# Attention by pair and side: one plain value buffer shared with the residual, filled by one PSUM copy

## The diff under test

Samples are ordered by pair and side everywhere. The block-diagonal `v_bd` and `res` become one buffer `v_res` of 4 x 8 x 33 elements per partition and step, in which each head of values and of residual has 32 elements and a 33rd that is set to one once. A single copy of 128x1024 fills it. The residual addition reads it with a stride of 33. An attend matmul now takes one sample: 40 rows, those of its side, and 33 columns, twice as many matmuls as before. The scores keep their number and sizes; within a group of heads the side now alternates inside the pair. The clears of `v_bd` are gone.

```diff
-        v_bd = sb("v_bd", [P, VB, STACKS, HEADS, MEMBERS, VW])
-        res = sb("res", [P, RB, PAIRS * OUT])
+        v_res = sb("v_res", [P, RB, PAIRS, 2 * HEADS, VW])
...
-                pool.tensor_tensor(y_sum[:, n % 3], res[:, n % RB], y_att[:, n % 2], ALU.add).then_inc(sum_ready, 1)
+                pool.tensor_tensor(y_sum[:, n % 3].rearrange("f (i h d) -> f i h d", i=PAIRS, h=HEADS), v_res[:, n % RB, :, HEADS:2 * HEADS, 0:DIM],
+                                   y_att[:, n % 2].rearrange("f (i h d) -> f i h d", i=PAIRS, h=HEADS), ALU.add).then_inc(sum_ready, 1)
...
-            for buf in range(VB):
-                pool.memset(v_bd[:, buf].rearrange("k a h m v -> k (a h m v)"), 0.0).then_inc(v_cleared, 1)
-                if buf == 0:
-                    low_part(1)
+            low_part(1)
+            pool.memset(v_res[:].rearrange("k b i h v -> k (b i h) v")[:, :, DIM:VW], 1.0).then_inc(ones_set, 1)
...
-                if n >= VB:
-                    act.wait_ge(o_made, 2 * (n - VB + 1))
-                for side in range(SIDES):
-                    for m in range(MEMBERS):
-                        nc.scalar.copy(v_bd[HALF * m:HALF * (m + 1), n % VB, side::SIDES, :, m, 0:DIM],
-                                       vr_bank[HALF * side:HALF * (side + 1), m::MEMBERS, 0:OUT].rearrange("k j (h d) -> k j h d", d=DIM)).then_inc(v_ready, 1)
                 if n >= RB:
+                    act.wait_ge(o_made, 2 * (n - RB + 1))
                     act.wait_ge(sum_ready, n - RB + 1)
-                nc.scalar.copy(res[:, n % RB].rearrange("f (i c) -> f i c", c=OUT), vr_bank[:, :, OUT:2 * OUT]).then_inc(r_ready, 1)
+                nc.scalar.copy(v_res[:, n % RB].rearrange("k i h v -> k (i h) v")[:, :, 0:DIM],
+                               vr_bank[:].rearrange("k i (h d) -> k (i h) d", d=DIM)).then_inc(vr_ready, 1)
...
-                for pair in range(HEADS // 2):
-                    for m in range(MEMBERS):
...
-                        for stack in range(STACKS):
-                            b = SIDES * (MEMBERS * (stack // SIDES) + m) + stack % SIDES
+                for heads in range(HEADS // 2):
...
+                    for i in range(PAIRS):
+                        for side in range(SIDES):
+                            tokens_of = slice(FIELDS * (SIDES * i + side), FIELDS * (SIDES * i + side + 1))
                             for t in range(2):
-                                mm = nc.tensor.matmul(s_buf[n % 2][HALF * m:HALF * m + FIELDS, t, at:at + FIELDS],
-                                                      kT[rows, n % 2, FIELDS * b:FIELDS * (b + 1)],
-                                                      qT[rows, n % 2, FIELDS * b:FIELDS * (b + 1)],
-                                                      start=(pair == 0 and stack == 0), stop=False, skip_group_check=True)
+                                mm = nc.tensor.matmul(s_buf[n % 2][HALF * side:HALF * side + FIELDS, t, at:at + FIELDS],
+                                                      kT[rows, n % 2, tokens_of], qT[rows, n % 2, tokens_of],
+                                                      start=(heads == 0 and i == 0), stop=False, skip_group_check=True)
...
-                    for h in range(HEADS):
+                    for a in range(2 * HEADS):
+                        i, h = 2 * j + a // HEADS, a % HEADS
+                        at = FIELDS * (PAIRS * (h // 2) + i)
                         for side in range(SIDES):
-                            at = FIELDS * (STACKS * (h // 2) + SIDES * j + side)
-                            mm = nc.tensor.matmul(o_bank[HALF * side:HALF * side + FIELDS, j, 0:8 * VW].rearrange("f (m h v) -> f m h v", m=MEMBERS, h=HEADS)[:, :, h],
-                                                  pT[:, n % 2, h % 2, at:at + FIELDS],
-                                                  v_bd[:, n % VB, SIDES * j + side, h],
-                                                  start=True, stop=True, skip_group_check=True)
+                            rows = slice(HALF * side, HALF * side + FIELDS)
+                            mm = nc.tensor.matmul(o_bank[rows, j, VW * a:VW * (a + 1)], pT[rows, n % 2, h % 2, at:at + FIELDS],
+                                                  v_res[rows, n % RB, i, h], start=True, stop=True, skip_group_check=True)
```

More of the change, by code:

```diff
@@ L20 @@
 GROUP = 8
-PAIRS, SIDES, MEMBERS, STACKS = 4, 2, 2, 4
+PAIRS, SIDES = 4, 2
 TOK = GROUP * FIELDS
@@ L26 @@
 SCORES = HEADS * FIELDS
-BLOCKS = GROUP * SCORES // (MEMBERS * QUAD)
+BLOCKS = GROUP * SCORES // (SIDES * QUAD)
 VW = DIM + 1
@@ L34 @@
 BIAS_HIGH, BIAS_LOW = HALF, HALF + QUAD
-C_PICK, C_REAL, C_MEMBER, C_ALL = 0, QUAD, QUAD + 1, QUAD + 1 + MEMBERS
-XB, VB, RB, YB = 4, 3, 4, 4
+C_PICK, C_SIDE, C_ALL = 0, QUAD, QUAD + SIDES
+XB, RB, YB = 4, 4, 4
 def chunks_of(steps):
@@ L112, in attention_kernel @@
         x_cleared = sem("x_cleared")
-        v_cleared = sem("v_cleared")
-        sums_set = sem("sums_set")
+        ones_set = sem("ones_set")
         bias_made = sem("bias_made")
@@ L129, in attention_kernel @@
         vr_made = sem("vr_made")
-        r_ready = sem("r_ready")
-        v_ready = sem("v_ready")
+        vr_ready = sem("vr_ready")
         m_parted = sem("m_parted")
@@ L149, in attention_kernel @@
         GROUPS = STEPS + LAG_STORE
-        V_PARTS = SIDES * MEMBERS
         LAST = STEPS - 1
@@ L218, in add_residual @@
                 pool.wait_ge(att_ready, 2 * (n + 1))
-                pool.wait_ge(r_ready, n + 1)
+                pool.wait_ge(vr_ready, n + 1)
                 if n >= 3:
                     pool.wait_ge(y_ready, n - 2)
-                pool.tensor_tensor(y_sum[:, n % 3], res[:, n % RB], y_att[:, n % 2], ALU.add).then_inc(sum_ready, 1)
+                pool.tensor_tensor(y_sum[:, n % 3].rearrange("f (i h d) -> f i h d", i=PAIRS, h=HEADS), v_res[:, n % RB, :, HEADS:2 * HEADS, 0:DIM],
+                                   y_att[:, n % 2].rearrange("f (i h d) -> f i h d", i=PAIRS, h=HEADS), ALU.add).then_inc(sum_ready, 1)
             pool.memset(x_high[:, :, PAD:PAD + REST].bitcast(F32), 0.0).then_inc(x_cleared, 1)
@@ L322, in _ @@
                     queries(n)
[L323 to L326, removed]
-                    for m in range(MEMBERS):
-                        rows = slice(HALF * m, HALF * (m + 1))
-                        nc.scalar.copy(v_bd[rows, n, :, :, m, DIM],
-                                       consts[rows, C_REAL:C_REAL + 1].unsqueeze(2).to_broadcast([HALF, STACKS, HEADS])).then_inc(sums_set, 1)
                 if n - LAG_SCORES == LAST:
@@ L384, in set_up_late @@
                 nc.vector.tensor_copy(ident[:], consts[:, C_PICK:C_PICK + QUAD]).then_inc(picks_ready, 1)
-                for member in range(MEMBERS):
-                    nc.vector.tensor_copy(pick[:, HALF * member:HALF * member + FIELDS],
-                                          consts[:, C_MEMBER + member:C_MEMBER + member + 1].to_broadcast([P, FIELDS])).then_inc(picks_ready, 1)
+                for side in range(SIDES):
+                    nc.vector.tensor_copy(pick[:, HALF * side:HALF * side + FIELDS],
+                                          consts[:, C_SIDE + side:C_SIDE + side + 1].to_broadcast([P, FIELDS])).then_inc(picks_ready, 1)
             def keys(n):
@@ L429, in normalise @@
                         dve.wait_ge(att_ready, 2 * n + j + 1)
-                        dve.wait_ge(r_ready, n + 1)
+                        dve.wait_ge(vr_ready, n + 1)
                         dve.wait_ge(y_ready, n - 2)
-                        nc.vector.tensor_tensor(y_sum[:, n % 3, half(j)], res[:, n % RB, half(j)], y_att[:, n % 2, half(j)],
-                                                ALU.add).then_inc(last_sum_ready, 1)
+                        nc.vector.tensor_tensor(y_sum[:, n % 3, half(j)].rearrange("f (i h d) -> f i h d", i=2, h=HEADS),
+                                                v_res[:, n % RB, 2 * j:2 * j + 2, HEADS:2 * HEADS, 0:DIM],
+                                                y_att[:, n % 2, half(j)].rearrange("f (i h d) -> f i h d", i=2, h=HEADS), ALU.add).then_inc(last_sum_ready, 1)
             for n in range(GROUPS):
@@ L489, in scores @@
                 pe.wait_ge(k_ready, n + 1)
-                for pair in range(HEADS // 2):
-                    for m in range(MEMBERS):
-                        if pair == 1:
-                            pe.wait_ge(first_heads_made, MEMBERS * n + m + 1)
-                        for stack in range(STACKS):
-                            b = SIDES * (MEMBERS * (stack // SIDES) + m) + stack % SIDES
-                            for t in range(2):
-                                rows = slice(DIM * (2 * pair + t), DIM * (2 * pair + t + 1))
-                                at = FIELDS * (STACKS * pair + stack)
-                                mm = nc.tensor.matmul(s_buf[n % 2][HALF * m:HALF * m + FIELDS, t, at:at + FIELDS],
```

(33 more changed lines are left out.)

## The program it belongs to

```python
q = (einsum('bfe,oe->bfo', x, Wq) + bq).reshape(B, F, H, D)
k = (einsum('bfe,oe->bfo', x, Wk) + bk).reshape(B, F, H, D)
v = (einsum('bfe,oe->bfo', x, Wv) + bv).reshape(B, F, H, D)
att = softmax(einsum('bfhd,bghd->bhfg', q, k) / sqrt(64), axis=-1)
out = einsum('bhfg,bghd->bfhd', att, v).reshape(B, F, H * D)
y = relu(out + einsum('bfe,oe->bfo', x, Wr) + br)
```

## Baseline

| | |
|---|---|
| Time, median of 3 runs | 160.04 us (158.96 to 161.25) |
| Profiled execution | 159.57 us |
| Its span, slowest core | 157.8 us (others 154.1 to 157.3) |
| TensorE matmuls (PE) busy | 143.9 us, 91% |
| Weight loads (PEld) busy | 127.9 us, 81% |
| ScalarE (ACT) busy | 132.5 us, 84% |
| GpSimd (POOL) busy | 117.1 us, 74% |
| VectorE (DVE) busy | 111.3 us, 71% |

### Profiler output for the unedited kernel

The page is one execution under the profiler, slowest core; times in us unless marked ns, Lnnn a source line. Parts: engine busy times, 40 slices in busy tenths (PEclk is TensorE's granted clock), DMA queues, the critical chain, the costliest instruction groups (busy, mean ns, idle before and its releaser), DMA issues.

```text
span 157.8 us, 8536 instructions; the slowest of 8 cores (154.1 to 157.8 us)
## 1 busy us (share of the span) xinstructions
PE 143.9 (91%) x3531; PEld 127.9 (81%) x3531; DVE 111.3 (71%) x368; ACT 132.5 (84%) x363; POOL 117.1 (74%) x119
## 2 busy tenths in 40 slices
PE   7489879999999999999999999999899999997840
PEld 2178768999999999999989999999699999996730
DVE  4566645877777777777778877777677777776761
ACT  3318864899999999999989999999789999997681
POOL 7764555588888888888877888888867888857750
PEclk9969987999999999999999999999999999999997
DMA  2999930001111111111010011111111111001123
GB/s 61 256 295 348 347 144 0 8 4 46 44 46 46 46 46 46 48 44 46 24 62 26 30 40 46 48 46 44 46 41 48 44 48 37 32 33 41 48 100 110
DMA packets 4471, 11.48 MB, mean 73 GB/s; under 512 B 912, under 2 KB 1168, under 8 KB 4176
## 3 DMA queue, kind: packets, MB, share of 16 engines
q1 hardware_dynamic: 4432, 10.93, 21.0%
HBM read 5.69 MB, written 5.24 MB: 69 GB/s over the span
## 4 chain that ended last, share of the span: by engine, by line
PE 77%; ACT 9%; issue 4%; DVE 3%; DMA 3%; POOL 2%; SPq 0%; ACTq 0%; DVEq 0%; POOLq 0%
PE s_buf L500 21%; PE o_bank L544 19%; PE vr_bank L456 19%; PE o_bank L456 10%; PE s_buf L523 7%; ACT v_bd L273 3%; DMA w_raw<-w_in 3%; ACT pT L297 2%; ACT res L278 1%; ACT y_rows L305 1%; POOL m_diag L214 1%; POOL y_sum L223 1%; DVE w_high L368 1%; DVE s_buf L398 1%; DVE y_att L424 1%
## 5 line engine op out<-in xcount | busy, mean ns | idle before, releaser
L214 POOL TENSOR_TENSOR m_diag<-m_split,ident 128x640 bf16<-128x640 bf16 x32 | 43.9, 1372 | 29.1 <-DVE m_split L413 27.4
L273 ACT COPY v_bd<-vr_bank 64x256 f32<-64x256 f32 x128 | 47.6, 372 | 4.0 <-PE vr_bank L456 1.6
L398 DVE TRANSPOSE_TENSOR_REDUCE s_buf<-s_buf 128x20 f32<-128x640 f32 x32 | 27.7, 865 | 22.2 <-PE s_buf L500 22.1
L500 PEld LDWEIGHTS s_buf<-qT,kT 32*40 32x40 f32 x2048 | 36.6, 115 | 8.2 <-issue 6.8
L500 PE MATMUL s_buf<-qT,kT 32*40 32x40 f32 x2048 | 40.5, 205 | 1.8 <-issue 0.9
L223 POOL TENSOR_TENSOR y_sum<-res,y_att 128x512 f32<-128x512 f32 x31 | 39.7, 1280 | 2.5 <-DVE y_att L424 0.3
L544 PE MATMUL o_bank<-v_bd,pT 128*40 128x66 f32 x1024 | 37.2, 225 | 2.1 <-ACT pT L297 0.9
L456 PE MATMUL vr_bank<-w_first,x_high 128*128 128x256 f32 x128 | 36.3, 315 | 0.9 <-ACT res L278 0.9
L544 PEld LDWEIGHTS o_bank<-v_bd,pT 128*40 128x40 f32 x1024 | 31.9, 118 | 4.5 <-issue 2.1
L456 PE MATMUL vr_bank<-w_second,x_low 128*128 128x256 f32 x128 | 32.9, 288 | 0.0
L424 DVE TENSOR_TENSOR y_att<-o_bank,r_sum 128x256 f32<-128x256 f32 x64 | 27.2, 425 | 4.3
(11 more groups left out here) (43 smaller groups left out, 113.1 us busy)
## 6 DMA issues: line engine op xcount, KB each, us to landing
y<-y_rows SPq DMA_DIRECT2D x64, 80.0 KB
x_raw<-xT_in SPq DMA_DIRECT2D x1, 2560.0 KB, 18.6
x_raw<-xT_in SPq DMA_DIRECT2D x1, 1280.0 KB, 11.2
x_raw<-xT_in SPq DMA_DIRECT2D x1, 640.0 KB, 8.1
x_raw<-xT_in SPq DMA_DIRECT2D x2, 160.0 KB, 4.8
x_raw<-xT_in SPq DMA_DIRECT2D x1, 320.0 KB, 5.5
w_raw<-w_in SPq DMA_DIRECT2D x1, 256.0 KB, 4.9
bias_raw<-bias_in SPq DMA_DIRECT2D x1, 160.0 KB, 3.2
```

Source lines behind the costliest of these rows:

```text
L214: pool.tensor_tensor(m_diag[:], m_split[:, n % 2].unsqueeze(2).to_broadcast([P, BLOCKS, QUAD]), ident[:].unsqueeze(1).to_broadcast([P, BLO ...
L273: nc.scalar.copy(v_bd[HALF * m:HALF * (m + 1), n % VB, side::SIDES, :, m, 0:DIM], vr_bank[HALF * side:HALF * (side + 1), m::MEMBERS, 0:OUT ...
L398: nc.vector.tensor_reduce(m_part[n % 2].rearrange("k (t b) -> k t b", t=2), s_buf[n % 2][:, :, 0:TOK].rearrange("k t (b c) -> k t b c", c= ...
L500: mm = nc.tensor.matmul(s_buf[n % 2][HALF * m:HALF * m + FIELDS, t, at:at + FIELDS], kT[rows, n % 2, FIELDS * b:FIELDS * (b + 1)], qT[rows ...
```

## Forecast, written ahead of the run

TensorE was taken to bound the middle, busy 19.95 of 20 us. From 160.0 us, minus 3.2 at the ends and between -1.6 and +5.4 for attend, came 155.2 to 162.2; forecast 157.5 us, range 152.0 to 162.5.

## Timing with the edit

Slower: a run takes 10.9% more time than it did.

The kernel became slower: 177.10 us, median of 5 executions (175.37 to 184.33), against 159.24 us for the kernel before in 5 of its own. The ratio is 1.109, 95% interval 1.101 to 1.116. The forecast was 157.5 us, and the time lies outside its range of 152.0 to 162.5 us. In some executions the cores of one half of the chip run longer and at a lower clock; the medians and ranges of this document are over all executions, the ratios and intervals leave those executions out, and the profiles of the kernel before and of the changed kernel with five copies come from such ones.

What follows compares the result with a forecast made beforehand.

Steps and rivals of the forecast that it cites:

- TensorE bounds the middle: Middle of the kernel: TensorE is busy for 19.95 of 20 us, and a step takes 4.18 us.
- The copy takes 1.02 us: ScalarE: five copies of 2.07 us a step become one of 1.02 us; the 1.05 us saved is slack in the middle.
- The ends give back 3.2 us: Two ends: the old copies for v_bd and res hold 6.3 us of the chain, and half of it, 3.2 us, should go.
- An attend instruction of 33 columns costs: TensorE attend, 64 instructions a step: 1.01 us if columns set the pace, 1.23 us with a floor, against 1.06 us before.
- a floor of 19 ns: TensorE attend: each instruction may cost at least near 19 ns, from its 40-column weight load; in all 5.4 us more.
- the worst case: TensorE attend: 1.23 us a step if each instruction has a minimum near 19 ns, in all 5.4 us more.
- The new score order is neutral: TensorE scores: the new order was taken as neither gain nor loss.
- -1.6 to +5.4 us: TensorE attend over the whole run: 1.6 us less if columns set the pace, 5.4 us more with a minimum per instruction.
- The price is in what one instruction costs: TensorE attend: 64 instructions stream the same columns as 32 did, so only the cost of one instruction matters.
- The strongest way to the slower side: Whole kernel: 19 ns minimum in all steps and ends giving back only 1 us make 164.4 us; slower by over 2% got 0.12.
- The overlap of the two sides: TensorE attend: sides in separate array rows and columns run together, saving 17 us in 32 steps; no row showed it.

## Review

### Why the prediction was wrong

The main cause of the loss is the number of TensorE instructions. The change cut each attend matmul of 66 columns into two of 33, from 110 to 142 matmul instructions a step, each with a weight load. Cutting them in the old kernel, with its buffer, its five copies and its score order untouched, took 174.4 us, 1.107 times before; the whole change measured 1.109. Halving the attend instructions of the changed kernel, by bf16, which also makes each one cheaper, gave 146.9 us.

The prediction went by these steps:

- *TensorE bounds the middle, with 4.18 us a step.* Right: the middle value was 4.19 us, and after the change TensorE was still the chain.
- *The copy takes 1.02 us and frees ScalarE by 1.05 us a step, which is slack in the middle.* Right: 1019 ns, ScalarE 132.5 to 97.9 us, no gain. Cutting the copy into five again took 176.4 us, no more than the change.
- *The ends give back 3.2 us, half of what the old copies had of the chain.* Mostly not seen. The first subtraction of the maxima came 1.1 us earlier (18.3 against 19.4 us, mean of eight cores), and the stretch behind the last one was 0.2 us longer. With the copy cut into five again the first one came at 18.0 us, so even this is not the copy's doing. What stood beside the old copies in the chain was not tested.
- *An attend instruction of 33 columns costs between 0.48 ns a column and a floor of 19 ns, together 1.01 to 1.23 us a step.* Mis-sized: it took 21 ns, 1.34 us a step, 0.28 more than before or 9.0 us in 32 steps where the worst case had 5.4. The 19 ns had been read from 40-column scores, the nearest row (1.19 us over the 62 instructions that the trace has of 64), and had been taken for a floor without a test. It depends on the kind of matmul: 15.6 ns in bf16, 21 ns in float32, the latter on 40 rows and on 128.
- *The new score order is neutral.* Wrong, in the change's favour: 1.19 to 1.04 us a step, 4.8 us in all. With this the undisturbed step rose only by 0.16 us, about 5 us in 32 steps, which is inside the -1.6 to +5.4 us that the forecast allowed: the price came out within its bounds by two errors that nearly cancelled, which is luck.
- *The price is in what one instruction costs.* This is the step that failed. It left out that the instructions must arrive, and that the clock may change. From the first to the last subtraction of the maxima the eight cores took 16.5 us more on average; the undisturbed step explains 0.16 x 31 = 5.0. Some 3.7 us are holes in attend, at distances of 126 matmuls, which is one 16 KB record of the instruction queue, and each hole ends 1.2 to 1.5 us after a record has come in. Of the remaining 7.8 us most is the low clock: in that stretch a core spends 16.2 us at 1.2 GHz, where a step takes 7.31 us in place of 4.34, so about 6.6 us by estimate (before, 0.9 us at 1.2 GHz); the mean clock of the whole run fell from 0.979 to 0.922.
- *The strongest way to the slower side, 164.4 us, by the floor and by ends that give back only 1 us.* Its direction was right, but it too stayed within the instruction's own price.

The same loss comes about without the low clock. In the old kernel with cut attend at 128 rows the clock stayed at 0.973, yet the time was 174.4 us: over the same stretch 15.6 us more than before, of which 0.32 x 31 = 9.9 are the undisturbed step and 4.4 the holes. When its scores were made 0.15 us faster the time stayed at 174.3, and the holes grew from 4.4 to 6.9 us. This is what a supply of instructions gives that holds the mean step near 4.7 to 4.8 us; part of the time at low clock in the changed kernel may then stand in the place of holes, which is not shown. What the lower clock alone costs there is not isolated.

Why the clock falls is not settled either. In the changed kernel all 21 falls between 30 and 155 us, on the eight cores, begin 0.8 to 2.2 us after a hole has begun, while at 128 rows such holes brought no fall there. In the old kernel with 64 attend instructions a step the clock was 0.973 at 128 rows and 0.867 at 40, mostly with no hole ahead of its falls, which points to the 40 rows, but that kernel also had two extra waits a step, of 0.27 us each. That a hole ends with the arrival of an instruction record is read from the times in the trace; why the records come no earlier is open, and no run changed the fetching.

The Trainium skill, TensorE: Matmul & The Clock Gate, section "Why this matters for your kernels", says that one matmul of 32 rows takes as long as one of 128. The runs agree for the single instruction, 21.0 ns at 40 alternating rows and 21.4 ns at 128, so dropping the zeros bought nothing. The overlap of the two sides, the prediction's unlikely way to a much shorter time, is not there: it would have taken half of 1.06 us a step, and 1.34 was measured.

### What to carry to other kernels

Count the TensorE instructions, not only the columns: divide the step by the number of matmuls with their loads. In these eight kernels, all of one structure, holes cost 3.7 us and more where the undisturbed step gave 31 to 32 ns, and 1.7 us and less from 33 ns on. Multiplying zeros in a fuller matmul can be cheaper than two smaller exact ones, and a float32 matmul counts as two. Time freed on an engine with slack, here 35 us of ScalarE, pays nothing, and a share of the chain is an upper bound for what its removal gives.

### What was not expected of the hardware

- TensorE stood with nothing to issue for 0.3 to 0.9 us at a time in the lines shown, every 125 to 126 matmuls with their loads, in two or three successive rounds, with 16 KB to a record of the instruction queue. In the changed kernel each of 72 such holes ended 1.2 to 1.5 us after a record had come in.
- The order of small matmuls sets their price. Scores of 32 rows and 40 columns took 1.04 us for 64 with the side changing at every second matmul, 1.19 us in the kernel before, and 1.37 us with the sides apart and the samples in another sequence. Why the last two differ was not tried.
- The granted clock fell with attend matmuls on 40 rows and not on 128, at the same instruction count and with holes in both. In the changed kernel each of 21 falls in the middle came 0.8 to 2.2 us after a hole began; the 40 rows as the reason are not isolated.
